# Second layer norm as a pipeline two blocks deep, with attention's first loads and the first expert rows reordered

## Chip, cores and metric

The kernel runs on one NeuronCore of one Trainium2 chip. The metric is the device time in microseconds of one execution. The engines have their own instruction queues and meet only in semaphores: TensorE (PE; its weight loads are PEld), VectorE (DVE), ScalarE (ACT), GpSimd (POOL) and SyncE (SP), which here issues nearly all transfers.

## The reference

One block of a vision transformer over 64 images of 14 x 14 = 196 tokens, 12544 rows of 256 channels:

```
h = patches(x) @ W.T + b
h = h + attention(layernorm(h))        # 16 heads, relative positions (Transformer-XL shift)
h = h + ffn(layernorm(h))              # shared network (hidden 1024) + 8 experts (hidden 512)

z = xf @ proj_w.T + proj_b             # xf = layernorm(h), one row per token
s = sigmoid(z) + expert_bias           # two experts per token, weights normalised
# each expert keeps its CAP best tokens; h_e = gelu(x @ fc1.T + b) @ fc2.T + b
```

The change touches no arithmetic. The part that matters most is the second `layernorm` with the router's logits `z`, and the splitting of each float32 value into a bfloat16 high half and a bfloat16 rest (low half), since the networks multiply with three products of halves.

## The kernel before

Five stages follow one another, each in `with stage(nc)`, which clears its semaphores on GpSimd and meets all engines at its end: `project` (tokens, first layer norm, q, k, v), `attend`, `normalise_rows` (second layer norm and logits), `shared_network` (which also routes, and scatters the rows to the experts' places), and `expert_networks`.

**`attend`** handles the 64 images in pairs. A slot is one quad of heads of one image (256 slots, 4 per image); a position (`position(i, r, c)`) is half a slot. Each engine runs its list of positions. TensorE computes the scores for the row maxima six slots ahead (`stage_s`, `LAG` = 6), then, once the maxima are back, the exponents' arguments (`stage_e`) and the products with the values (`stage_v`). The operands are stacked in `L`, `U`, `K`, double-buffered by pair. `load_stacks(n, u, m)` issues eight transfers (7 of 196 KB and one of 98 KB) for half of the heads, `load_key_rows(u)` three for constant rows, `load_tokens` three, `load_h0` one. Rows 96 and 97 of `L` and `U` take the maxima: VectorE copies them to `mrow` (L894), SyncE stores them with four transfers (L713). Row 98 of `K` and `U` is the corner row, which VectorE sets with memsets (L847, L849) under the semaphore `corners`; the key rows' last two (96, 97) lie in the same memset, so SyncE waits for `corners` before `load_key_rows`. SyncE's order at the start is a plain list (below, "the change"), and its loop over positions, with the first copy of the maxima, comes after it.

**`normalise_rows`** has 25 blocks of 512 rows (the last has 256), four tiles of 128 rows in each. Per block: load `hin` (L1166); VectorE takes `bn_stats` (L1257) and `bn_aggr` (L1263) per tile; ScalarE the deviation `std` (L1210); VectorE `rstd` (L1266) and the normalised rows `xf` (L1271, four instructions); ScalarE the high half `xs` (L1220); GpSimd the low half (L1237); SyncE stores both (L1185). TensorE turns `xf` (L1308) into `psT`; ScalarE copies it to `xT` (L1223); TensorE makes the logits `psZ` (L1294, four products), ScalarE copies them (`zT`, L1215), TensorE turns them back (`psB`, L1301) and VectorE adds the bias (`z`, L1277). `hin`, `xf` and `xs` have two buffers, everything else one. The order per engine is that of `position(n, u)`: VectorE does moments, reciprocal and normalise of block n+2, then the bias of block n; ScalarE does deviation of n+2, logits of n+1, high half and turned copy of n+2. The first networks' weights are split in the same stage at block 2: four ScalarE copies in one go (L1202, L1203), four GpSimd subtractions in one go (L1241, L1243).

**`shared_network`** and **`expert_networks`** run steps of 512 rows. Their input comes by transposing loads (`dma_start_transpose`) into `xT`; SyncE issues them. GpSimd sends rows to `scratch_xe` with indirect transfers (L1507), done before the last shared steps. The experts' first two transposing loads (`load_rows(0, 0)`, `load_rows(1, 1)`, L1971) are the first thing of their stage.

Of the kernel before, what the change touches and what calls it, by code (L numbers as in the profile page):

```python
# [12 lines left out]
ALU = mybir.AluOpType  # L13
# [517 lines left out]
def attend(nc, d):  # L531
# [8 lines left out]
    with stage(nc) as ctx:  # L540
# [53 lines left out]
        keys_in = [semaphore(nc, ctx, f"p2_key_rows_loaded{u}") for u in range(2)]  # L594
        zeroed = semaphore(nc, ctx, "p2_zero_ready")
# [34 lines left out]
        with nc.Block() as block:  # L630
            @block.sync
            def _(sp):
# [30 lines left out]
                def load_key_rows(u):  # L663
# [4 lines left out]
                    sp.dma_start(K[u][STACK:ROWS], table[3 * DK:3 * DK + 2]).then_inc(keys_in[u], 16)  # L668
# [23 lines left out]
                load_h0(1, 1)  # L692
# [9 lines left out]
                def position(i, r, c):  # L702
# [139 lines left out]
            def _(dve):  # L842
                for s in (chosen, s_max, mch, mrow_ok, nrm, num_ok, h1_ok):
                    s.open(dve)
                for u in range(2):
                    for n, (dst, column, value) in enumerate(((K[u], TILE, 1.0), (U[u], TILE - 1, NEVER))):
                        nc.vector.memset(dst[STACK:CORNER], 0.0).then_inc(corners, 1)  # L847
                        dve.wait_ge(corners, 4 * u + 2 * n + 1)
                        nc.vector.memset(dst[STACK:CORNER, :, column:PAIR:S], value).then_inc(corners, 1)  # L849
# [67 lines left out]
            def _(pe):  # L917
# [3 lines left out]
                pe.wait_ge(keys_in[0], 16 * 3)  # L921

                def stage_s(s, q, g, u, c, n):
# [3 lines left out]
                    if isinstance(s, int) and s == 2 * QUADS and c == 0:  # L927
                        pe.wait_ge(keys_in[1], 16 * 3)
# [24 lines left out]
                def stage_e(s, k, q, g, u, c):  # L953
# [3 lines left out]
                    if isinstance(s, int) and s == 0 and c == 0:  # L957
                        pe.wait_ge(made_v32, 4)
                        pe.wait_ge(setup, 16 * 2)
# [1305 lines left out]
```

## Time and profile before

| | us |
|---|---|
| median of 3 runs | 3303.82 (3302.6 to 3304.65) |
| profiled execution, its time | 3310.55 |
| its span, first to last instruction | 3308.8 |
| TensorE busy | 3017.7 (91%) |
| VectorE busy | 2365.4 (71%) |
| GpSimd busy | 1909.7 (58%) |
| ScalarE busy | 1632.1 (49%) |
| mean granted clock of TensorE | 0.952 of 2.4 GHz |

All times in the text are microseconds from the span's first instruction, of this one execution. By stage: `project` until about 640, `attend` from 652 to 1924, the second layer norm from 1931 to 2090, the shared network from 2092 to 2632, the experts from 2638 to the end. In a timeline row, the bracket gives the idle time of that engine ahead of the instruction and what ended it; `x4` is the number of instructions merged, and the second number then reaches from the first one's start to the last one's end. SPq rows are the issue of transfers, not their flight. "To landing" is from issue to completion.

### The profile page before, as it was taken

How to read it: one execution, taken by the hardware profiler on the slowest of the kernel's cores; microseconds unless marked ns; L12 is line 12 of the kernel's file. 1: busy time of each engine (PE TensorE's matmuls, PEld its weight loads, DVE VectorE, ACT ScalarE, POOL GpSimd, SP SyncE). 2: the span in 40 equal slices, each digit the busy share in tenths (PEclk: the TensorE clock that was granted, in tenths of full speed). 3: DMA queues.
4: the chain of work that ended last, by engine and by line, in shares of the span. 5: the costliest groups of instructions: out<-in, count | busy, mean ns of one | idle time of the engine just before them, and what ended most of it. 6: DMA issues, size and time to landing. Idle time of an engine off the chain costs nothing. (4 is left out here: it accounts for less than half of the span.)

```text
span 3308.8 us, 84550 instructions
## 1 busy us (share of the span) xinstructions
PE 3017.7 (91%) x32742; PEld 2307.4 (70%) x32827; DVE 2365.4 (71%) x5616; ACT 1632.1 (49%) x3331; POOL 1909.7 (58%) x2093
## 2 busy tenths in 40 slices
PE   6998889479999999999999947799999899999998
PEld 6787778358887888888888722476666666666665
DVE  5788788568888888888888747786333367777775
ACT  4666666326665666666666635434444322222221
POOL 2555555326666666666666634546677256666666
PEclk9999999759999999999999969899999999999999
DMA  5665666455666556665566436323675344787432
GB/s 162 185 207 184 199 194 207 132 118 149 168 163 161 153 145 167 165 167 152 149 163 164 122 118 203 110 64 84 167 175 168 95 85 71 109 116 109 74 55 39
DMA packets 594619, 464.66 MB, mean 140 GB/s; under 512 B 289385, under 2 KB 571549, under 8 KB 593780
## 3 DMA queue, kind: packets, MB, share of 16 engines
q1 hardware_dynamic: 549528, 430.82, 49.9%
q0 software_dynamic: 44736, 29.00, 5.2%
q8 instruction: 235, 3.85, 0.5%
q14 instruction: 120, 0.98, 0.1%
HBM read 230.00 MB, written 212.77 MB: 134 GB/s over the span
## 5 line engine op out<-in xcount | busy, mean ns | idle before, releaser
L2014 POOL DMA_INDIRECT out<-ex_y,ex_rows x248 | 412.6, 1664 | 302.7 <-DVE ex_y L2117 240.5
L872 DVE TENSOR_REDUCE p_mx<-p_psS 98x2 f32<-98x390 f32 (+1 forms) x1024 | 527.4, 557 | 0.0
L818 ACT ACTIVATE p_after<-p_psF 98x392 f32<-98x392 f32 x512 | 254.9, 498 | 479.1 <-PE p_psF L964 479.0
L821 ACT ACTIVATE p_probs<-p_psE 98x392 f32<-98x392 f32 x1024 | 449.0, 495 | 0.0
L866 DVE COPY_PREDICATED p_psS<-p_later,p_psD 98x196 f32<-98x196 uint32 x1024 | 330.6, 362 | 116.0 <-PE p_psS L950 107.5
L767 POOL TENSOR_SCALAR_AFFINE_SELECT p_after<-p_after 98x392 f32<-98x392 f32 x512 | 273.6, 534 | 238.9 <-ACT p_after L818 238.8
L771 POOL TENSOR_SCALAR_AFFINE_SELECT p_probs<-p_probs 98x392 f32<-98x392 f32 x512 | 273.8, 535 | 85.5 <-ACT p_probs L821 79.8
L987 PE MATMUL p_psO<-p_probs,p_v 98*32 98x196 f32 x4096 | 279.4, 345 | 2.1 <-POOL p_probs L771 2.1
L1531 ACT ACTIVATE sh_g<-sh_psG,sh_first_b 128x512 f32<-128x512 f32 (+1 forms) x200 | 135.7, 679 | 286.3 <-PE sh_psG L104 275.4
L1507 POOL DMA_INDIRECT scratch_xe<-sh_xs,sh_sidx x196 | 202.3, 1032 | 74.4 <-issue 55.0
L104 PE MATMUL sh_psG<-sh_xT,sh_first_w1h 128*128 128x512 bf16 (+1 forms) x776 | 231.3, 379 | 13.1 <-DMA sh_blk<-in_blk 11.5
L934 PE MATMUL p_psD<-p_K,p_U 96*98 96x98 bf16 (+1 forms) x2048 | 187.6, 215 | 37.7 <-DVE p_later L853 30.3
L104 PE MATMUL sh_psY<-sh_first_w2h,sh_gh 128*128 128x256 bf16 x784 | 214.4, 274 | 0.1
L104 PE MATMUL sh_psY<-sh_first_w2h,sh_gl 128*128 128x256 bf16 x784 | 214.4, 273 | 0.0
L104 PE MATMUL sh_psY<-sh_first_w2l,sh_gh 128*128 128x256 bf16 x784 | 214.4, 273 | 0.0
L934 PEld LDWEIGHTS p_psD<-p_K,p_U 96*98 96x98 bf16 x2048 | 160.0, 128 | 75.0 <-DVE p_later L853 30.4
L2051 ACT ACTIVATE ex_g<-ex_psG,ex_first_b 128x512 f32<-128x512 f32 (+1 forms) x128 | 85.6, 669 | 253.5 <-PE ex_psG L104 253.5
L964 PE MATMUL p_psF<-p_U,p_K 98*98 98x98 bf16 x2048 | 180.2, 211 | 25.7 <-DMA p_U<-p_mrow 25.5
L104 PE MATMUL p_psH<-p_wh,p_xh 128*112 128x256 bf16 x672 | 185.4, 276 | 16.9 <-DVE p_xl L353 16.9
L2051 ACT ACTIVATE ex_g<-ex_psG,ex_b 128x512 f32<-128x512 f32 (+1 forms) x128 | 85.6, 669 | 230.0 <-PE ex_psG L104 230.0
L441 POOL TENSOR_TENSOR p_st<-p_k,p_st 128x784 bf16<-128x784 f32 x32 | 56.1, 1753 | 236.4 <-ACT p_st L327 236.4
L104 PE MATMUL p_psH<-p_wl,p_xh 128*112 128x256 bf16 x672 | 185.2, 276 | 0.0
(293 smaller groups left out, 9309.0 us busy)
## 6 DMA issues: line engine op xcount, KB each, us to landing
scratch_stack<-p_st SPq DMA_DIRECT2D x64, 784.0 KB
p_L<-scratch_stack SPq DMA_DIRECT2D x192, 196.0 KB, 4.3
p_U<-scratch_stack SPq DMA_DIRECT2D x192, 196.0 KB, 4.5
scratch_xe<-p_zero SPq DMA_DIRECT2D x32, 1152.0 KB, 6.0
p_x<-in_x SPq DMA_DIRECT2D x16, 1344.0 KB, 10.7
p_x<-in_x SPq DMA_DIRECT2D x16, 1008.0 KB, 8.9
p_K<-scratch_stack SPq DMA_DIRECT2D x64, 196.0 KB, 4.0
p_vraw<-scratch_v SPq DMA_DIRECT2D x32, 392.0 KB
```

The costliest lines, as they stand in the source:

```text
L104: last = nc.tensor.matmul(out, a, b, start=start and k == 0, stop=stop and k == len(todo) - 1)
L767: nc.gpsimd.affine_select(after[c][:], after[c][:], pattern=[[0, 4], [-1, TILE]], compare_op=ALU.is_ge, fill=nothing, base=-2, channel_mul ...
L771: nc.gpsimd.affine_select(diagonal, diagonal, pattern=[[0, 4], [1, TILE]], compare_op=ALU.is_ge, fill=nothing, base=0, channel_multiplier= ...
L818: act.activation(after[c][:].rearrange("p h t -> p (h t)"), psF[:, 0:4 * TILE], ACT.Exp, scale=DK ** -0.5).then_inc(p_ok.sem, 1)
L821: act.activation(probs[c][:, b, :], psE[:, b, 0:PAIR], ACT.Exp, scale=DK ** -0.5).then_inc(p_ok.sem, 1)
L866: nc.vector.copy_predicated(own[:, :, c * TILE:(c + 1) * TILE], later[:].unsqueeze(1).broadcast_to([TILE, 2, TILE]), upper).then_inc(chose ...
L872: nc.vector.tensor_reduce(mx[g1][:, c, 4 * q1 + 2 * b:4 * q1 + 2 * b + 2], own, AX.X, ALU.max).then_inc(s_max.sem, 1)
L934: last = nc.tensor.matmul(psD[:, j * TILE:j * TILE + wide], U[u][0:STACK, h][:, mid], K[u][0:STACK, h][:, mid.start + 1:mid.start + 1 + wi ...
L964: last = nc.tensor.matmul(psF[:, j * TILE:(j + 1) * TILE], K[u][0:ROWS, h][:, mid], U[u][0:ROWS, h][:, mid], start=True, stop=True)
L987: nc.tensor.matmul(psO[32 * j:32 * j + 32, 0:S], v32[u][:, 2 * g + c, 4 * q + j, :], probs[c][:, j // 2, (j % 2) * S:(j % 2 + 1) * S], sta ...
L1507: nc.gpsimd.indirect_dma_start(out=sent_rows(d), out_offset=bass.IndirectOffsetOnAxis(ap=sidx[:, n * BLOCK + t, k:k + 1], axis=0), in_=xs[ ...
L2014: nc.gpsimd.indirect_dma_start(out=d["out"], out_offset=bass.IndirectOffsetOnAxis(ap=rows[w][0:height, at:at + 1], axis=0), in_=y[u][0:hei ...
```

## The change

Three parts.

1. `attend`: the corner rows are set by GpSimd, ahead of its other memsets. The key rows' last two are a transfer of their own, `load_key_ends`, with its own semaphore, waited for by `stage_e` only. SyncE no longer waits for corners ahead of the first key rows. Of the second pair, the key ends, the second half of the stacks, the tokens and h0 are issued after the first image's maxima.
2. `normalise_rows`: `hin` has four buffers, the small tiles and the PSUM tiles two. Each engine's order is written out: VectorE normalise(n), moments(n+2), reciprocals(n+1), bias(n-3); ScalarE high half(n), turned copy(n), deviation(n+2), logits(n-1); TensorE turned rows(n), logits(n-1), turned logits(n-2). The weights' high halves come one per block in blocks 2 to 5; the low halves are cut in eight, one each behind blocks 6, 8, ..., 20.
3. `shared_network` issues the experts' first two transposing loads, into a tile that is now allocated earlier (`Weights.xT`), before the store of its last step, and waits for them at its end; `expert_networks` no longer issues them.

```diff
 # attend, SyncE
-                    sp.dma_start(K[u][STACK:ROWS], table[3 * DK:3 * DK + 2]).then_inc(keys_in[u], 16)
+                def load_key_ends(u):
+                    sp.dma_start(K[u][STACK:ROWS], d["keyrows"][3 * DK:3 * DK + 2]).then_inc(key_ends_in[u], 16)
...
                 load_stacks(0, 0, 0)
-                sp.wait_ge(corners, 2)
                 load_key_rows(0)
                 load_stacks(0, 0, 1)
                 load_tokens(0, 0)
+                sp.wait_ge(corners, 2)
+                load_key_ends(0)
                 for dst, name in ((wo, "wo"), (bo, "bo")):
                     sp.dma_start(dst[:], d[name]).then_inc(setup, 16)
                 load_h0(0, 0)
                 load_stacks(1, 1, 0)
+                load_key_rows(1)
                 sp.wait_ge(corners, 8)
-                load_key_rows(1)
-                load_stacks(1, 1, 1)
-                load_tokens(1, 1)
-                load_h0(1, 1)
...
                                                      mrow[g1][HEADS * part:HEADS * (part + 1), :]).then_inc(m_in.sems[g1], 16)
+                        if k == -1:
+                            load_key_ends(1)
+                            load_stacks(1, 1, 1)
+                            load_tokens(1, 1)
+                            load_h0(1, 1)
 # attend, GpSimd (removed from VectorE, same loop)
+                for u in range(2):
+                    for n, (dst, column, value) in enumerate(((K[u], TILE, 1.0), (U[u], TILE - 1, NEVER))):
+                        nc.gpsimd.memset(dst[STACK:CORNER], 0.0).then_inc(corners, 1)
+                        pool.wait_ge(corners, 4 * u + 2 * n + 1)
+                        nc.gpsimd.memset(dst[STACK:CORNER, :, column:PAIR:S], value).then_inc(corners, 1)
+                        pool.wait_ge(corners, 4 * u + 2 * n + 2)
 # attend, TensorE
-                pe.wait_ge(keys_in[0], 16 * 3)
+                pe.wait_ge(keys_in[0], 16 * 2)
...
                     if isinstance(s, int) and s == 0 and c == 0:
+                        pe.wait_ge(key_ends_in[0], 16)
 # normalise_rows, SyncE
+                load(0)
+                load(1)
                 for dst, name in ((ident, "ident"), (wz, "proj_w"), (bz, "proj_b")):
                     sp.dma_start(dst[:], d[name]).then_inc(setup, 16)
+                load(2)
+                load(3)
 # normalise_rows, ScalarE
+                deviation(0)
+                deviation(1)
+                for n in range(BLOCKS + 1):
+                    if n < BLOCKS:
+                        high_half(n)
+                        turned_rows(n)
+                    if n + 2 < BLOCKS:
+                        deviation(n + 2)
+                    if n:
+                        logits(n - 1)
+                    if 2 <= n < 2 + len(hi_parts):
+                        if n == 2:
+                            act.wait_ge(w_in, 16 * 4 * len(networks))
+                        hi, raw = hi_parts[n - 2]
+                        act.activation(hi[:], raw[:], ACT.Copy).then_inc(wh_ok, 1)
 # normalise_rows, GpSimd, behind the low half of block n
+                    if 6 <= n < 6 + 2 * len(lo_parts) and n % 2 == 0:
+                        k, lo, raw, hi = lo_parts[(n - 6) // 2]
+                        pool.wait_ge(wh_ok, k + 1)
+                        nc.gpsimd.tensor_tensor(lo, raw, hi, ALU.subtract)
 # normalise_rows, VectorE
+                def normalise(n):
+                    here, u = tiles_in(n), n % 2
+                    dve.wait_ge(mv_ok.sem, mv_ok.at(n))
+                    dve.wait_ge(rstd_ok.sem, rstd_ok.at(n))
+                    dve.wait_ge(xl_ok.sem, xl_ok.at(n - 2))
+                    dve.wait_ge(t_ok.sem, t_ok.at(n - 2))
...
+                moments(0)
+                moments(1)
+                reciprocals(0)
                 dve.wait_ge(setup, 16 * 3)
...
+                for n in range(BLOCKS + 3):
+                    if n < BLOCKS:
+                        normalise(n)
+                    if n + 2 < BLOCKS:
+                        moments(n + 2)
+                    if n + 1 < BLOCKS:
+                        reciprocals(n + 1)
+                    if n >= 3:
+                        keep_logits(n - 3)
 # normalise_rows, TensorE
+                for n in range(BLOCKS + 2):
+                    if n < BLOCKS:
+                        turn_rows(n)
+                    if 1 <= n < BLOCKS + 1:
+                        logits(n - 1)
+                    if n >= 2:
+                        turn_logits(n - 2)
 # shared_network, SyncE
+                    if n == steps - 1:
+                        for k in range(steps, steps + 3):
+                            sp.wait_ge(rows_sent[k % 3], sent_before(k))
+                        for v in range(2):
+                            sp.dma_start_transpose(next_rows[v][:], row_halves(d, v * WHOLE, WHOLE)).then_inc(next_in, 16)
                     if known(n, 0, steps):
                         sp.wait_ge(yev_ok.sem, yev_ok.at(n))
...
+                sp.wait_ge(next_in, 32)
 # expert_networks, SyncE
-                load_rows(0, 0)
-                load_rows(1, 1)
                 load_table(0, 0)
```

## Rows read from the trace of the kernel before

**Rows 1.** Windows: us; busy PE, PEld, DVE, ACT, POOL; PE clock; DMA share; GB/s.

```profile
652.00:703.00 51.00, 19.86 (x144) 14.59 (x145) 35.04 (x69) 1.51 (x2) 6.91 (x10) 0.50 0.93 207
656.00:700.00 44.00, 19.50 (x140) 14.22 (x140) 32.28 (x67) 0.23 (x1) 4.70 (x5) 0.50 1.01 223
1925.00:2093.00 168.00, 95.66 (x394) 40.04 (x394) 104.36 (x349) 74.74 (x108) 64.65 (x30) 0.80 0.54 176
1976.00:2083.00 107.00, 77.17 (x322) 31.28 (x323) 78.23 (x278) 52.89 (x82) 42.33 (x21) 0.90 0.61 193
2626.00:2643.00 17.00, 5.53 (x49) 4.67 (x48) 1.95 (x3) 0.00 (x0) 0.00 (x0) 0.71 0.39 101
```

**Rows 2.** Timeline, opening of attention: start us, us, engine, line, tile.

```profile
652.05 1.84 POOL L745 MEMSET p_v<- 98x1024 f32 x2
...
652.77 2.67 DVE L847 MEMSET p_K<- 3x3136 uint32 x1 [16.16 <-issue]
...
666.65 0.57 PE L934 MATMUL p_psD<-p_K,p_U 96*98 96x98 bf16 x4 [30.30 <-DVE p_later L853]
...
688.67 0.24 DVE L894 COPY p_mrow<-p_psM 32x196 bf16<-32x196 bf16 x1
...
691.80 4.00 SPq L713 DMA_DIRECT2D p_L<-p_mrow  x2
...
702.63 0.57 PE L964 MATMUL p_psF<-p_U,p_K 98*98 98x98 bf16 x4 [9.31 <-DMA p_U<-p_mrow]
```

**Rows 3.** DMA issues from 664.5 to 665: KB each, us to landing.

```profile
p_U<-scratch_stack SPq DMA_DIRECT2D x1, 196.0 KB, 8.0
```

**Rows 4.** Tile views p_hin (two lines) and p_mrow (last line).

```profile
L1271 DVE TENSOR_SCALAR p_xf<-p_hin,p_mv,p_rstd x98: 399/402/3919, 1940.7 to 2083.5; 128x256 f32<-128x256 f32 x98
...
DMA to landing us min/median/max: 3.2/3.9/4.9
...
DMA to landing us min/median/max: 1.7/2.7/8.6
```

**Rows 5.** Timeline, start of the second layer norm.

```profile
1930.85 0.95 SPq L1166 DMA_DIRECT2D p_hin<-scratch_h  x2
...
1936.78 1.41 DVE L1257 BATCH_NORM_STATS2 p_stats<-p_hin 128x6 f32<-128x256 f32 x4 [5.57 <-DMA p_bz<-in_proj_b]
...
1940.65 1.38 DVE L1271 TENSOR_SCALAR p_xf<-p_hin,p_mv,p_rstd 128x256 f32<-128x256 f32 x4
```

**Rows 6.** Timeline, one block of the layer norm in its rhythm.

```profile
2001.25 1.39 DVE L1257 BATCH_NORM_STATS2 p_stats<-p_hin 128x6 f32<-128x256 f32 x4
...
2001.68 1.04 ACT L1220 ACTIVATE p_xs<-p_xf 128x1024 bf16<-128x1024 f32 x1
...
2002.80 2.12 POOL L1237 TENSOR_TENSOR p_xs<-p_xf,p_xs 128x1024 bf16<-128x1024 f32 x1 [2.69 <-ACT p_xs L1220]
...
2004.06 1.98 DVE L1271 TENSOR_SCALAR p_xf<-p_hin,p_mv,p_rstd 128x256 f32<-128x256 f32 x4
...
2006.06 1.39 DVE L1257 BATCH_NORM_STATS2 p_stats<-p_hin 128x6 f32<-128x256 f32 x4
```

**Rows 7.** Timeline, the weights' low halves on GpSimd.

```profile
1962.44 4.05 POOL L1243 TENSOR_TENSOR sh_first_w2l<-p_sh_raw,sh_first_w2h 128x2048 bf16<-128x2048 f32 x1
...
1962.73 10.29 DVE L1271 TENSOR_SCALAR p_xf<-p_hin,p_mv,p_rstd 128x256 f32<-128x256 f32 x4 [0.29 <-DVE p_rstd L1266]
```

**Rows 8.** Timeline, TensorE in the layer norm's first blocks.

```profile
1945.19 3.58 PE L1294 MATMUL p_psZ<-p_xT,p_wz 128*8 128x512 f32 x4 [1.11 <-ACT p_xT L1223]
...
1948.70 1.97 PE L1308 MATMUL p_psT<-p_ident,p_xf 128*128 128x128 f32 x8
```

**Rows 9.** Timeline, from the shared network to the experts.

```profile
2626.75 5.71 SPq L1436 DMA_DIRECT2D out<-sh_y  x2
...
2637.91 4.12 SPq L1971 DMA_TRANSPOSE ex_xT<-scratch_xe  x2
...
2642.23 0.14 PEld L104 LDWEIGHTS ex_psG<-ex_xT,ex_first_w1h 128*128 128x128 bf16 x2 [11.34 <-issue]
```

More of the change, by code:

```diff
@@ L594, in attend @@
         keys_in = [semaphore(nc, ctx, f"p2_key_rows_loaded{u}") for u in range(2)]
+        key_ends_in = [semaphore(nc, ctx, f"p2_key_end_rows_loaded{u}") for u in range(2)]
         zeroed = semaphore(nc, ctx, "p2_zero_ready")
@@ L1148, in normalise_rows @@
         w_in, wh_ok = plain("weights_loaded"), plain("weights_hi")
-        passed = {e: plain("passed_" + e) for e in ("sp", "dve", "pe")}
         def rows_of(n):
             return bass.ds(n * WHOLE, tiles_in(n) * GROUP)
-        def positions(eng, position):
-            for n in range(-2, BLOCKS):
-                position(n, n % 2)
+        hi_parts = [(x.w1h, raw[0]) for x, raw in zip(networks, raws)] + [(x.w2h, raw[1]) for x, raw in zip(networks, raws)]
+        lo_parts = []
+        for k, (hi, raw) in enumerate(hi_parts):
+            lo = (networks[k % 2].w1l, networks[k % 2].w2l)[k // 2]
+            middle = raw.shape[1] // 2
+            lo_parts += [(k, lo[:, at], raw[:, at], hi[:, at]) for at in (slice(0, middle), slice(middle, raw.shape[1]))]
         with nc.Block() as block:
@@ L1280, in _, with moments @@
-                positions(dve, position)
+                def moments(n):
+                    here, u = tiles_in(n), n % 2
+                    dve.wait_ge(h_in[n % 4], 16 * (n // 4 + 1))
+                    for t in range(here):
+                        last = nc.vector.bn_stats(stats[u][:, t, :], hin[n % 4][:, t, :])
+                    last.then_inc(stats_ok.sem, 1)
+                    dve.wait_ge(stats_ok.sem, stats_ok.at(n))
+                    dve.wait_ge(std_ok.sem, std_ok.at(n - 2))
+                    for t in range(here):
+                        last = nc.vector.bn_aggr(mv[u][:, t, :], stats[u][:, t, :])
+                    last.then_inc(mv_ok.sem, 1)
@@ new lines, in reciprocals @@
+                def reciprocals(n):
+                    here, u = tiles_in(n), n % 2
+                    dve.wait_ge(std_ok.sem, std_ok.at(n))
+                    nc.vector.reciprocal(rstd[u][:, 0:here], std[u][:, 0:here]).then_inc(rstd_ok.sem, 1)
+                def normalise(n):
+                    here, u = tiles_in(n), n % 2
+                    dve.wait_ge(mv_ok.sem, mv_ok.at(n))
+                    dve.wait_ge(rstd_ok.sem, rstd_ok.at(n))
+                    dve.wait_ge(xl_ok.sem, xl_ok.at(n - 2))
+                    dve.wait_ge(t_ok.sem, t_ok.at(n - 2))
+                    for t in range(here):
+                        last = nc.vector.tensor_scalar(xf[u][:, t, :], hin[n % 4][:, t, :], mv[u][:, t, 0:1], rstd[u][:, t:t + 1],
+                                                       ALU.subtract, ALU.mult)
+                    last.then_inc(xf_ok.sem, 1)
@@ L1312, in _, with turn_rows @@
-                positions(pe, position)
-def shared_network(nc, d, ready, scores):
+                def turn_rows(n):
+                    u = n % 2
+                    pe.wait_ge(xf_ok.sem, xf_ok.at(n))
+                    pe.wait_ge(xT_ok.sem, xT_ok.at(n - 2))
+                    for h in range(2):
+                        for t in range(tiles_in(n)):
+                            last = nc.tensor.transpose(psT[u][:, h, t * GROUP:(t + 1) * GROUP], xf[u][:, t, h * 128:(h + 1) * 128],
+                                                       ident[:])
+                    last.then_inc(t_ok.sem, 1)
@@ new lines, in logits, with turn_logits @@
+                def logits(n):
+                    cols, u = tiles_in(n) * GROUP, n % 2
+                    pe.wait_ge(xT_ok.sem, xT_ok.at(n))
+                    pe.wait_ge(zT_ok.sem, zT_ok.at(n - 2))
+                    for h in range(2):
+                        last = nc.tensor.matmul(psZ[u][:, 0:cols], wz[:, h, :], xT[u][:, h, 0:cols], start=(h == 0), stop=(h == 1))
+                    last.then_inc(z_ok.sem, 1)
+                def turn_logits(n):
+                    u = n % 2
+                    pe.wait_ge(zT_ok.sem, zT_ok.at(n))
+                    pe.wait_ge(zw_ok.sem, zw_ok.at(n - 2))
+                    for t in range(tiles_in(n)):
+                        last = nc.tensor.transpose(psB[u][:, t, :], zT[u][:, t * GROUP:(t + 1) * GROUP], ident[0:EXPERTS, 0:EXPERTS])
+                    last.then_inc(zz_ok.sem, 1)
@@ L1893, in transfers @@
             return Transfers(nc, ctx, weights + x, per)
-        xT = [sb(f"xT{u}", [128, 4, WHOLE], BF16) for u in range(2)]
+        xT = ready.xT
         raw1, raw2 = sb("raw1", [128, 2, hidden]), sb("raw2", [128, chunks, C])
```

172 lines of the change are left out of this document (56 added, 116 removed).

## The prediction

> **What bounds the kernel now.** I read the stage-by-stage windows first, since a share over the whole span mixes stages with different limits. In attention and in the feed-forward networks TensorE is nearly always busy and nothing in the change touches their steady work. What the change touches are three short places where TensorE is not the bound: the opening of attention, the second layer norm, and the hand-over from the shared network to the experts [rows 1]. Between them they hold 236 us, and TensorE works for 121 of these.
>
> Opening of attention: the timeline shows TensorE's first product at 666.65, released by VectorE, which from 652.77 until just before that has worked through four pairs of corner memsets (13 to 14 us, the large ones 2.67 each). Later the row maxima are ready at 688.67, but SyncE issues their first copy only at 691.80, needs 4 us for two, and TensorE then sits 9.31 us until the last copy lands [rows 2]. The transfer engines are full there (share 1.01 at 223 GB/s from 656 to 700): the maxima queue behind loads of the second image pair, which TensorE does not want yet [rows 1].
>
> Layer norm: one block of 512 rows takes 2006.06 - 2001.25 = 4.81 us, and no engine is full: VectorE 78.2, ScalarE 52.9, GpSimd 42.3, TensorE 77.2 of 107 us in 21 blocks [rows 1, 6]. The chain is normalise (VectorE), high half and turned copy, then deviation (ScalarE, in that order), reciprocal, normalise. VectorE's moments lie beside ScalarE, but the deviation queues behind two copies. So a wait across engines sets the rhythm. From the first to the last pass of normalise it is 142.8 us; less the last block's own 0.9, 24 intervals take 141.9, or 5.91 each, 1.1 above the clean period [rows 4]. Two things make up that 1.1. The weights' low halves keep GpSimd busy without a break, and a normalise of four passes then takes 10.29 us instead of about 1.4 [rows 5, 7]. And TensorE's logits sometimes run at half the granted clock (3.58 us for a block) and are in the loop [rows 8].
>
> Expert hand-over: the first transposing loads are issued at 2637.91, and TensorE is released by them at 2642.23 [rows 9].
>
> **Attention's opening.** The eight memsets move to GpSimd, so VectorE starts on masks that were asked for at 652. What ends TensorE's first wait is then the key rows. A slice issued eight loads (1.5 MB) behind them landed at 664.58 + 8.0 = 672.6 [rows 3]; at 223 GB/s that is 6.7 us, so they land near 665.9, and allowing for overlap at the tail 665.6. Gain 1.0; bounds 0 and 3. On GpSimd a memset of 1024 elements takes 0.92 us [rows 2], so 3136 words take about 2.9 and at worst (6272 elements unpacked) 5.7; four pairs end between 665 and 677. Behind them on GpSimd's queue stand the zero and value memsets, wanted by TensorE only at 692, and on SyncE's queue the wait for all eight, which it reaches after some 26 more issues, past 670. Both are covered, so I cost them at nothing; past 688 each us would be paid in full.
>
> The second gain is larger. Two end rows, half the stack loads, the tokens and h0 of the second pair (2.76 MB) now follow the maxima in the queue. At 223 GB/s the queue is empty 12 us earlier, at about 687 instead of 700. The maxima are ready at 688.7 - 1.0 = 687.7; four issues of 0.5 to 0.6 us, the last landing 2.7 us after its issue [rows 4], put them at 692.3. TensorE's seventh score step ends at 693.3 - 1.0 = 692.3 too. So the first E product moves from 702.63 to about 692.5: 10.1 us for the whole place. The moved loads are wanted four slots (about 18 us) later, at 710, and land by 702. Bounds: 7 (the maxima meet a leftover queue of 3 us) and 11.
>
> **Layer norm.** Start: moments no longer wait for the constants. The rows issued at 1930.85 land 3.9 us later, at 1934.8 [rows 4, 5]. The chain from there to the first normalise was 1940.65 - 1936.78 = 3.9 us; the second block's moments fill VectorE meanwhile, until 1938.7, and with a reciprocal behind them normalise starts at 1938.9. Gain 1.75.
>
> Period: moments and deviation run two blocks ahead, so the loop through ScalarE is open. VectorE's own work is 78.2 / 21 = 3.7 us a block, TensorE's 77.2 / 21 = 3.7, ScalarE's 2.5, GpSimd's 2.0 [rows 1]. I don't take 3.7, because of a coupling that the rows show. The normalise that starts at 2004.06, while GpSimd subtracts until 2004.92, ends 1.12 after that subtraction; beside four GpSimd instructions in a row each of its four passes waited for one [rows 6, 7]. In the new order GpSimd's subtraction starts 0.05 + 1.12 after normalise ends and takes 2.12, so it ends at +3.3; VectorE comes back to normalise at 3.7 - 1.4 = +2.3, is held until +3.3, and finishes 1.12 later: 4.4 us a block. 24 intervals: 105.6.
>
> Weights: the low halves are now eight pieces behind every second block. A large one takes half of 4.05, so 2.0 us, and holds three of the four passes once more: +1.7. A small one, 1.1 us, costs +0.7. Together 4 x 1.7 + 4 x 0.7 = 9.6. Their ScalarE parts (blocks 2 to 5) fit: 1024 elements take 1.04 [rows 6], 2048 then about 1.9, and 2.5 + 1.9 = 4.4.
>
> Clock: at the low level a block costs TensorE 3.58 + 1.97 plus a small transpose, about 6.1 us [rows 8]. The first blocks run there until the clock rises: 2. Later dips (granted 0.90 now) partly vanish in 0.7 us of slack a block: 4. Sum 121.2 against 141.9, so 20.7, with the start 22.5. Between large weight pieces the share of TensorE falls to some 60%, so more dips are possible there; that is in the range.
>
> The pages on this: the Trainium skill (SBUF — State Buffer, Who interferes with whom) calls the shared port pair of VectorE and GpSimd an exclusive lock, "Issue order, not op shape, decides who blocks". The rows agree for the case that GpSimd came first. By the same rule a normalise that starts first would hold GpSimd instead, and the 4.4 would fall to 3.7; that is a rival below.
>
> **Experts.** The two transposing loads move ahead of the last store of the shared network. On SyncE they take 4.12 us [rows 9], in the gap between the issues of the last two stores: the row that holds both runs from 2626.75 to 2632.46, some 0.4 us each, so the gap is 2627.2 to 2632.1; cover 0.8 us, and if they took 4 us each the store would be 3 us late. GpSimd scatters nothing any more (0.00 busy) [rows 1], so the wait for the scatters is free. The first load lands 4.3 us after issue, so both land by 2634, when the store's also lands. TensorE then starts at 2638 instead of 2642.2: gain 4, bounds 1 and 4.5.
>
> **Sum.** 10 + 22.5 + 4 = 36.5 us. Profiled span 3308.8 - 36.5 = 3272; its execution took 3310.55, the runs' median is 3303.82, 6.7 less, and the same difference taken from the median gives 3267.
>
> **Rivals.**
> (a) Forecast: lock-coupled period of 4.4. 3267. Chance 0.58.
> (b) Normalise comes first. If ScalarE is late by more than 1.2 us (weights, low clock), VectorE passes unhindered and GpSimd follows in the next moments; if that phase holds, the period is 3.7: 17 us less, 3250. Against it: ScalarE has nothing queued when normalise ends. 0.17.
> (c) Half clock throughout: 24 x 6.1 = 146.4, so the layer norm gains nothing (4.5 lost, 1.75 won) and 14 - 3 remain: 3293. The rows speak against it, since 0.90 is granted at a busy share of 0.72 and this share rises. The Trainium skill (TensorE: Matmul & The Clock Gate, What's actually happening) says that "activity releases the throttle", which points the same way. 0.08.
> (d) Only the layer norm pays: the attention loads that were moved are late in their new place and the last store is delayed; 3 us of 14 stay: 3278. 0.12.
> (e) Slower: corner rows on GpSimd. If its memset on three partitions is not packed and takes a fixed multiple of VectorE's 2.67 us [rows 2], the wait for all eight holds SyncE and with it the maxima. It decides from (688 - 652) / 4 = 9 us a pair, and eats all gains from (688 + 37 - 652) / 4 = 18 us; at 20 us a pair the kernel takes 3311. Against it: 0.92 us for 1024 elements. 0.03.
> (f) The change does nothing measurable, the gains being given back at a later wait: 3303. 0.02.
>
> Range: (b) and the good ends of the others give 3248; (a) with attention 7, experts 1 and half of the blocks at the low clock gives 3288. A measurement of this kernel tells about 0.2% (6.6 us) from no change. Faster 0.95, the same 0.02, slower 0.03.
>
> **What would show it.** Attention: VectorE free at about 657, first product at 665 to 666, the wait on the maxima under 1 us instead of 9.31. Layer norm: 1939 to the last normalise at about 2060; normalise near 1.98 us or more beside each subtraction; period 4.4. If it is 3.7, (b) holds; if logits take 3.58 in most blocks, (c). Experts: no transposing load at the start of the stage, TensorE's wait there about 7 us instead of 11.34. The forecast is wrong if ScalarE's waits (logits before the next high half) rather than the lock set the period, or if the moved loads block SyncE.

## The result, and the profile after

The changed kernel takes 3270.32 us in the median of 4 runs (3264.71 to 3276.84), the one before, run again beside it, 3304.24 (3302.6 to 3311.64): ratio 0.9894, 95% interval 0.9869 to 0.9918. That is 33.9 us less, where 36.5 had been forecast (3267). The profiled execution of after took 3272.42, its span is 3270.7; against the span of before it is 38.1 shorter.

Four marks that both traces have divide these 38.1. Up to the layer norm's first load (1930.85 before, 1919.63 after) 11.2 are gained; from there to the shared network's first product 24.8 (169.0 to 144.2); from there to the experts' first product 3.3; from there to the end 1.2 are lost.

Windows of after, with the columns of [rows 1]: opening of attention (twice), layer norm in its rhythm:

```profile
652.00:693.00 41.00, 19.28 (x141) 14.22 (x142) 23.53 (x58) 1.51 (x2) 29.32 (x18) 0.50 0.84 190
656.00:687.00 31.00, 14.38 (x105) 10.71 (x105) 18.26 (x45) 0.23 (x1) 25.51 (x18) 0.50 1.02 225
1967.00:2042.00 75.00, 60.01 (x245) 25.09 (x244) 74.16 (x215) 41.85 (x60) 42.78 (x22) 0.84 0.64 200
```

What leads up to the first numerator product now takes 41 us instead of 51. The transfer engines are still full until 687 (1.02), but not beyond (0.28 from 687 to 690). In the layer norm VectorE went from 78.2 of 107 us to 74.2 of 75: it has become the engine that is never free, though part of that is time in which it is held, as the next rows show.

Timeline of after, opening of attention (the rows of before are [rows 2]):

```profile
652.19 5.32 POOL L751 MEMSET p_K<- 3x6272 bf16 x1 [11.95 <-POOLq L51]
...
656.68 0.90 DVE L858 CAST p_ident<-p_ident 98x98 bf16<-98x98 f32 x1 [20.06 <-DMA p_never<-in_never]
...
666.21 0.54 PE L941 MATMUL p_psD<-p_K,p_U 96*98 96x98 bf16 x4 [29.85 <-DMA p_K<-in_keyrows]
...
674.57 0.23 POOL L753 MEMSET p_U<- 3x32 bf16 x1
...
688.53 0.24 DVE L901 COPY p_mrow<-p_psM 32x196 bf16<-32x196 bf16 x1
...
688.86 1.19 SPq L714 DMA_DIRECT2D p_L<-p_mrow  x2
690.09 1.22 SPq L714 DMA_DIRECT2D p_U<-p_mrow  x2
...
692.97 0.53 PE L974 MATMUL p_psF<-p_U,p_K 98*98 98x98 bf16 x4
```

The last row has no bracket: TensorE waits for nothing there, where it waited 9.31 for the maxima. Their issue follows VectorE's copy by 0.33 us (start to start) instead of 3.13, and two issues take 1.2 instead of 4.00. The large memsets take 5.32 on GpSimd, twice VectorE's 2.67, and the last corner is done at 674.8; SyncE, which waits for all eight memsets, gets there at 678.6.

Timeline of after, layer norm: VectorE's normalise (L1293) against GpSimd's low half (L1257) and weight pieces (L1261), with TensorE's logits (L1338):

```profile
1923.53 1.41 DVE L1273 BATCH_NORM_STATS2 p_stats<-p_hin 128x6 f32<-128x256 f32 x4 [3.43 <-DMA p_hin<-scratch_h]
...
1927.41 1.38 DVE L1293 TENSOR_SCALAR p_xf<-p_hin,p_mv,p_rstd 128x256 f32<-128x256 f32 x4 [0.19 <-DVE p_rstd L1284]
...
1960.64 5.07 DVE L1293 TENSOR_SCALAR p_xf<-p_hin,p_mv,p_rstd 128x256 f32<-128x256 f32 x4
1961.32 2.12 POOL L1257 TENSOR_TENSOR p_xs<-p_xf,p_xs 128x1024 bf16<-128x1024 f32 x1 [3.68 <-ACT p_xs L1219]
1963.40 2.16 POOL L1261 TENSOR_TENSOR sh_first_w1l<-p_sh_raw,sh_first_w1h 128x1024 bf16<-128x1024 f32 x1
1965.77 1.97 PE L1329 MATMUL p_psT<-p_ident,p_xf 128*128 128x128 f32 x8 [3.52 <-DVE p_xf L1293]
1966.88 2.12 POOL L1257 TENSOR_TENSOR p_xs<-p_xf,p_xs 128x1024 bf16<-128x1024 f32 x1 [1.32 <-ACT p_xs L1219]
1967.60 2.53 DVE L1293 TENSOR_SCALAR p_xf<-p_hin,p_mv,p_rstd 128x256 f32<-128x256 f32 x4
1967.67 3.58 PE L1338 MATMUL p_psZ<-p_xT,p_wz 128*8 128x512 f32 x4
...
1971.29 0.59 ACT L1231 ACTIVATE p_zT<-p_psZ 8x512 f32<-8x512 f32 x1 [2.30 <-PE p_psZ L1338]
1971.78 1.04 ACT L1219 ACTIVATE p_xs<-p_xf 128x1024 bf16<-128x1024 f32 x1
1972.01 3.19 DVE L1293 TENSOR_SCALAR p_xf<-p_hin,p_mv,p_rstd 128x256 f32<-128x256 f32 x4
...
1972.89 2.16 POOL L1257 TENSOR_TENSOR p_xs<-p_xf,p_xs 128x1024 bf16<-128x1024 f32 x1 [3.89 <-ACT p_xs L1219]
...
1977.09 3.31 DVE L1293 TENSOR_SCALAR p_xf<-p_hin,p_mv,p_rstd 128x256 f32<-128x256 f32 x4
```

From 1967.60 to 1972.01 is one period of the plain kind, 4.41. Its normalise starts inside a subtraction of GpSimd that ends at 1969.00 and itself ends at 1970.13, 1.13 later: one pass was held, three ran behind it. The block at 1960.64 met the subtraction and a large weight piece one after the other: 5.07 for four passes that take 1.38 when nothing stands against them (1927.41). The interval from 1972.01 to 1977.09 is 5.08, although the next weight piece starts only at 1975.01, when the normalise is nearly done; the two ScalarE rows ahead of it say why ("Why the forecast came out").

Timeline of after, hand-over to the experts ([rows 9] before):

```profile
2590.42 0.37 SPq L1480 DMA_DIRECT2D out<-sh_y  x1
2590.91 5.62 SPq L1512 DMA_TRANSPOSE ex_xT<-scratch_xe  x2
2594.98 0.69 DVE L1822 TENSOR_TENSOR sh_y<-sh_psY,sh_h 128x512 f32<-128x512 f32 x1 [4.05 <-PE sh_psY L104]
2596.64 0.51 SPq L1480 DMA_DIRECT2D out<-sh_y  x1
2602.90 0.38 SPq L2016 DMA_DIRECT2D ex_table<-scratch_xe  x1
2603.29 1.03 PE L104 MATMUL ex_psG<-ex_xT,ex_first_w1h 128*128 128x512 bf16 x2 [8.45 <-DVEq L2167]
```

The last store's data are ready at 2595.67, its issue comes at 2596.64, 0.97 late behind the transposing loads. TensorE starts 0.4 us after the experts' stage opens, where it used to wait for its rows there.

### The profile page after: what moved, and what is told of

Same layout as the page of the kernel before. It is cut to its first block and busy times, and to the rows that moved or that the text cites. A ratio compares the mean times of both kernels' runs of the same rounds, so it can differ in the third digit from the quotient of the medians.

```text
span 3270.7 us, 84643 instructions
## 1 busy us (share of the span) xinstructions
PE 3018.4 (92%) x32827; PEld 2307.2 (71%) x32827; DVE 2372.0 (73%) x5608; ACT 1635.2 (50%) x3331; POOL 1934.6 (59%) x2105
```

## The experiments

### Each part by itself

The three parts of the change lie in three functions, so each was put alone on the kernel before. No further diff is needed: part 1, 2 or 3 of the diff above.

> The kernel before with only the attention part of the change (corner memsets on GpSimd, first key rows ahead of the corners, the second pair's loads behind the maxima). If the trace comparison is right that this part gave 11.2 us by the start of the layer norm, of which 9.7 were there at the first numerator product and stay, this kernel takes 3304 - 11 = 3293 us (ratio 0.9967), its first numerator product starts near 693 us of the span, and the layer norm and the experts run as before. If part of the gain in the layer norm of the whole change hangs on attention ending early (another clock, other DMA traffic), it shows as a difference between this gain plus that of the layer norm alone and the 34 us of the whole. My prediction had 10 us here.

> The kernel before with only the layer norm written as a pipeline two blocks deep (the later stages still load their own rows as before). By the comparison of the traces the stretch from its first load to the shared network's first product falls from 169.0 to 144.2 us: 3304 - 25 = 3279 us (ratio 0.9925). My prediction had 22.5 us. If the early load of expert rows were what shortened this stretch's end, the gain would be under 22.

> The kernel before with only the first expert rows' transposing loads issued ahead of the shared network's last store. TensorE's wait for the first expert rows should fall from 11.3 us to some 8.5 (8.72 in the whole change), so 3304 - 2.5 to 3 = 3301 us (ratio 0.9992); my prediction had 4. If it were worth nothing because the transfer itself only starts later, the wait stays at 11 and the time at 3304.

| | median us | ratio to before, 95% |
|---|---|---|
| attention alone | 3294.56 (10 runs) | 0.9971 (0.9946 to 0.9995) |
| layer norm alone | 3283.39 (8 runs) | 0.9934 (0.9914 to 0.9954) |
| experts alone | 3306.04 (10 runs) | 1.0006 (0.9985 to 1.0027) |

By these ratios, in us of 3303, the first two are 9.6 and 21.8, together 31.4; by the same measure the whole change is 35.0 and, timed again (below), 41.6. By the medians they are 8.2 and 19.3, and the whole change 33.9 and 37.5. Each of these numbers has an interval of 7 to 8 us on either side, so they add up within it, but a few us of interplay would not show here. The traces are sharper: the layer norm's stretch is as long alone as in after (below). The experts' part can't be told from zero by its time. Its trace shows TensorE's wait at 9.13 instead of 11.34. From VectorE's last result of the shared network to the experts' first product 10.4 to 10.7 us pass in the three profiles without this part (before, attention alone, layer norm alone), and 7.6 to 8.5 in the nine with it. So it is worth 2 to 3 us, and only the traces say so.

Timeline of attention alone, its first score product and first numerator product:

```profile
663.77 0.54 PE L941 MATMUL p_psD<-p_K,p_U 96*98 96x98 bf16 x4 [29.80 <-DMA p_K<-in_keyrows]
...
690.98 0.53 PE L974 MATMUL p_psF<-p_U,p_K 98*98 98x98 bf16 x4
```

Timeline of experts alone, the experts' first product:

```profile
2632.25 1.01 PE L104 MATMUL ex_psG<-ex_xT,ex_first_w1h 128*128 128x512 bf16 x2 [9.13 <-DVEq L2126]
```

From the first score product to the first numerator product attention alone needs 27.2 us; the kernels with the old order need 36.0 (before) and 35.3. The new layer norm takes 144.3 from its first load to the shared network's first product when it is alone (1933.65 to 2077.95) and 144.2 in after. The old one is not so even: 169.0 in before, 166.5 in attention alone, 162.9 in experts alone. The 24.8 of the pair of traces was the best case; 19 to 25 is what the layer norm gives.

### Attention: the queue or the memsets

```diff
                 load_key_rows(1)
                 sp.wait_ge(corners, 8)
+                load_key_ends(1)
+                load_stacks(1, 1, 1)
+                load_tokens(1, 1)
+                load_h0(1, 1)
...
-                        if k == -1:
-                            load_key_ends(1)
-                            load_stacks(1, 1, 1)
-                            load_tokens(1, 1)
-                            load_h0(1, 1)
```

> The kernel after, but the second pair's key end rows, half stacks, tokens and h0 are issued where they were before, ahead of the maxima, and wait for all corners as before. If the time in the opening comes from keeping these DMAs off the SP queue and the DMA engines while the maxima's transfers wait, the first numerator product goes back from 693 to 700 to 703 us and the kernel is about 7 to 10 us slower than after. If it came from the corner memsets and VectorE's earlier start instead, the first numerator product stays within 2 us of 693.

Timeline of this kernel, maxima to first numerator product:

```profile
687.94 4.86 SPq L676 DMA_DIRECT2D p_vnext<-scratch_v  x1
691.77 0.24 DVE L900 COPY p_mrow<-p_psM 32x196 bf16<-32x196 bf16 x1
...
695.42 4.30 SPq L718 DMA_DIRECT2D p_L<-p_mrow  x2
...
706.61 0.57 PE L973 MATMUL p_psF<-p_U,p_K 98*98 98x98 bf16 x4 [10.20 <-DMA p_U<-p_mrow]
```

Its first score product is at 669.33, so from there it is 37.3 us instead of 26.8: 10.5 lost, the wait of 10.20 back, and the issue is 3.65 us behind the copy, since SyncE is still issuing loads when the maxima are ready. How much of the loss is SyncE's own queue and how much that of the transfer engines is not told apart. The whole of the second gain comes from keeping those loads out of the queue. The memsets alone give only the earlier first product: it comes 12.6 us after the stage's first stack load with the new order (653.57 to 666.21 in after) and 13.5 with the old one (651.05 to 664.52 in layer norm alone). The time of the whole kernel, 3273.16 in 3 runs, doesn't settle anything by itself: it is 3 us above after's median, and the intervals reach 8 us (after) and 13 us (this kernel) to either side.

### Attention: where the cover of the memsets ends

```diff
+                        nc.gpsimd.memset(dst[STACK:CORNER], 0.0).then_inc(again, 1)
+                        pool.wait_ge(again, 2 * u + n + 1)
                         nc.gpsimd.memset(dst[STACK:CORNER], 0.0).then_inc(corners, 1)
```

> The kernel after, but GpSimd clears each of the four corner tiles twice: 4 x 5.3 = 21 us more on its queue, so its corners are done near 696 us instead of 675, and v's constants and GpSimd's first value copies near 698 instead of 677. My prediction called the memsets free until GpSimd passes 688 us, and every microsecond after that paid in full. By that the first numerator product moves from 693 to about 700 or later and the time rises by 7 to 12 us. If the cover were longer (nothing waits for the key ends until much later), the first numerator product stays at 693; if GpSimd's memsets hold VectorE beside them, the maxima come later by more than GpSimd's own delay allows.

Timeline of this kernel:

```profile
684.96 0.24 DVE L904 COPY p_mrow<-p_psM 32x196 bf16<-32x196 bf16 x1
...
691.99 0.23 POOL L756 MEMSET p_U<- 3x32 bf16 x1
...
692.66 1.19 SPq L715 DMA_DIRECT2D p_L<-p_mrow  x2
```

The corners are done at 692.22 and SyncE, which waits for all eight, issues the maxima 0.44 later, though they had been ready since 684.96. The first numerator product comes 34.8 us after the first score product instead of 26.8 (661.53 to 696.37): 8.1 lost, of which 7.3 are the time from maxima to corners. The prediction's rule (free until the maxima are ready, then every microsecond in full) holds, and so does the place of rival (e); its price was not there, since one pair takes 11.0 us here only because each large memset is done twice, and 5.6 in after. VectorE's copies and maxima take the same 0.83 and 1.03 us a pair beside the memsets as without them. The time of the whole, 3276.32 in 3 runs (ratio 0.9903, 0.9869 to 0.9938), is 6 us above after's median, which by itself is within the noise.

### Layer norm: what sets 4.41 us

GpSimd subtracts one tile of four. Three quarters of the low halves are left out, so its time is not one that a right kernel could have.

```diff
-                    nc.gpsimd.tensor_tensor(xs[u][:, 0:here, 1, :], xf[u][:, 0:here], xs[u][:, 0:here, 0, :], ALU.subtract)
+                    nc.gpsimd.tensor_tensor(xs[u][:, 0:1, 1, :], xf[u][:, 0:1], xs[u][:, 0:1, 0, :], ALU.subtract)
```

> The kernel after, but GpSimd subtracts the low half of only one tile in four of a block (the other three low halves are left zero, which leaves out part of the computation). GpSimd's 2.13 us a block fall to about 0.55. Theory A (the period is the loop of normalise, high half, low half that holds the next normalise): a normal block falls from 4.41 to about 3.3 to 3.8 us, its normalise from 2.52 to about 1.4, and 24 intervals from 117.5 to about 92 to 100. Theory B (TensorE's or ScalarE's own work sets it): the normalise is short, but the period stays at 4.2 to 4.4 and VectorE waits at it instead.

Timeline of this kernel, one block:

```profile
1971.54 0.67 POOL L1261 TENSOR_TENSOR p_xs<-p_xf,p_xs 128x256 bf16<-128x256 f32 x1 [2.29 <-ACT p_xs L1220]
...
1972.26 1.38 DVE L1297 TENSOR_SCALAR p_xf<-p_hin,p_mv,p_rstd 128x256 f32<-128x256 f32 x4
1973.56 1.40 DVE L1277 BATCH_NORM_STATS2 p_stats<-p_hin 128x6 f32<-128x256 f32 x4
```

A normal block takes 3.27 us (VectorE's own work and nothing else), its normalise 1.38, and the 24 intervals 92.3 instead of 117.5 (the kernel 3237.45 us, 2 runs). Neither TensorE nor ScalarE stands in the way at 3.27. The lock-coupled loop sets the period.

### Layer norm: the price of the weights' low halves

The eight pieces on GpSimd are left out (the weights' low halves stay zero).

```diff
-                        nc.gpsimd.tensor_tensor(lo, raw, hi, ALU.subtract)
```

> The kernel after without the eight subtractions that make the low halves of the first weights on GpSimd (they are left zero: part of the computation is left out). My prediction priced them at 9.6 us over the 24 intervals (four large at 1.7, four small at 0.7). The trace of after has the blocks beside large pieces at about 7.0 instead of 4.41 or 5.1. If the pieces are what makes those blocks long, the 24 intervals fall from 117.5 to 106 to 109 us; if the long blocks come from the clock dips or late loads, 117 stays.

24 intervals take 106.9 us (the kernel 3253.67, 2 runs), and from the ninth on, past the loads and ScalarE's copies of the weights, fourteen in a row lie between 4.40 and 4.42. So the pieces, with all that they bring about, cost 10.6 (117.5 in after; 117.3 in its second profile). Windows of this kernel, in the same columns:

```profile
1967.00:1987.00 20.00, 15.31 (x74) 6.42 (x72) 19.73 (x64) 13.06 (x20) 10.64 (x5) 1.00 0.76 244
1987.00:2007.00 20.00, 14.21 (x73) 6.77 (x74) 19.79 (x64) 12.81 (x19) 8.61 (x5) 1.00 0.74 235
```

The clock is whole here; in after it is 0.84 over the same part. The dips behind the first blocks belong to the pieces: from the eighth block on after has six stretches at the low level and this kernel none. The one that begins at 1964.4 (granted 1.00 before, 0.50 behind) falls into the 3.52 us in which TensorE stood still before 1965.77, and its next logits took 3.58. So the 10.6 hold two things, the normalise that a piece holds and the dips, and this experiment takes both away at once.

### Layer norm: the halves in two pieces

Each block's high and low halves are made in two pieces of two tiles, `xf_ok` and `x_hi` counting twice per block.

```diff
-                    for t in range(here):
-                        last = nc.vector.tensor_scalar(...)
-                    last.then_inc(xf_ok.sem, 1)
+                    for a, b, by in pieces(n):          # (0, 2, 1), (2, here, 1)
+                        for t in range(a, b):
+                            last = nc.vector.tensor_scalar(...)
+                        last.then_inc(xf_ok.sem, by)
```

> The kernel after, but each block's high half (ScalarE) and low half (GpSimd) are made in two pieces of two tiles, the first as soon as two tiles are normalised. Theory A (the period of 4.41 us is the loop: four normalise passes end, 1.06 us of ScalarE, 2.13 us of GpSimd during which VectorE's next normalise is held, the passes that remain): the first piece's 0.55 us of ScalarE then lies under the last two passes, GpSimd is done about 2.1 us after the last pass instead of 3.3, VectorE's other work (1.95 us) still fits before it, and a normal block takes 3.4 to 3.9 us, its normalise 1.4 to 1.9 us instead of 2.52; the 117.5 us from the first to the last normalise fall to about 102 to 106, the time to 3255 to 3259. Theory B (TensorE at the low clock, with 3.6 to 4.1 us of its own work a block, or ScalarE with 3.0 us in a chain, sets the period): the blocks stay at 4.2 us or more and the time is within 5 us of the kernel after.

3261.58 us (4 runs), ratio 0.9863 (0.9828 to 0.9897). From the layer norm's first load to the shared network's first product 132.1 instead of 144.2; 24 intervals 105.9 instead of 117.5, theory A's upper end; the time lies 3 us above its 3255 to 3259. Timeline of this kernel:

```profile
1987.02 1.67 DVE L1306 TENSOR_SCALAR p_xf<-p_hin,p_mv,p_rstd 128x256 f32<-128x256 f32 x4
...
1988.62 1.13 ACT L1227 ACTIVATE p_xs<-p_xf 128x512 bf16<-128x512 f32 x2
1989.31 2.27 POOL L1268 TENSOR_TENSOR p_xs<-p_xf,p_xs 128x512 bf16<-128x512 f32 x2 [1.75 <-ACT p_xs L1227]
1990.57 2.33 DVE L1306 TENSOR_SCALAR p_xf<-p_hin,p_mv,p_rstd 128x256 f32<-128x256 f32 x2
```

Plain blocks take 3.54 to 3.55. GpSimd starts 0.6 us after the normalise ends instead of 1.17 (ScalarE is late: it has the logits' copy ahead of the first piece), and still meets the next normalise. Blocks with a weight piece take up to 6.6.

### The weights' low halves on VectorE, and after once more

```diff
 # gpsimd
-                    if 6 <= n < 6 + 2 * len(lo_parts) and n % 2 == 0:
-                        k, lo, raw, hi = lo_parts[(n - 6) // 2]
-                        pool.wait_ge(wh_ok, k + 1)
-                        nc.gpsimd.tensor_tensor(lo, raw, hi, ALU.subtract)
 # vector, behind keep_logits(n - 3)
+                        nc.vector.tensor_tensor(lo, raw, hi, ALU.subtract)
 # attend, gpsimd
-                        nc.gpsimd.memset(dst[STACK:CORNER], 0.0)
+                        nc.gpsimd.memset(dst[STACK:CORNER].bitcast(mybir.dt.uint32), 0)
```

This comes on top of the two pieces.

> The kernel with the halves in two pieces (3262 us), with the eight subtractions for the weights' low halves moved from GpSimd to VectorE behind its other work of a block, and GpSimd's corner memsets written as 32-bit words. Theory A (a piece on GpSimd costs by holding VectorE's normalise for its own length, 1.2 or 2.2 us; on VectorE it costs its own time and nothing is held): at 1.3 to 1.4 us for a piece of 1024 elements and 0.7 for one of 512 the eight add 8 us instead of the 12 to 14 that they add now, the 24 intervals go from 107 to 101 to 104 us, and the time to 3257. Theory B (GpSimd's low halves hold VectorE's subtraction just as they hold the normalise, since it lies in the same stretch): nothing gained, 107 or more. The corner memsets: as words they should take 2.7 us each as VectorE's did, or stay at 5.3 if GpSimd is bound by something else than the count of elements; either way the first numerator product does not move, since the maxima and not the corners come last there.

> The kernel after itself, unchanged, beside the next one on one chip, to have a time for the two to be compared by: 3270 us, the layer norm's stretch from its first load to the shared network's first product 144 to 146 us as in every kernel that has this layer norm, and its 24 intervals 117 to 118 us.

On one chip: after 3264.46 us (6 runs, 3255.08 to 3272.43; ratio 0.9874, 0.9849 to 0.9900), this kernel 3249.29 (5 runs, 3247.20 to 3254.68; ratio 0.9838, 0.9813 to 0.9863). It beats both kernels: its slowest run is below after's fastest. Load to product 130.0 us, 24 intervals 103.6, in theory A's range. Its profiled span, 3247.6, is 22.7 below that of after in the same batch (3270.3), more than the 14.0 of the layer norm; the rest is not in places that the edit touches (7.2 of it lies in the steady part of attention). Timeline of this kernel:

```profile
651.64 2.71 POOL L751 MEMSET p_K<- 3x3136 uint32 x1 [11.68 <-POOLq L51]
...
692.81 0.53 PE L974 MATMUL p_psF<-p_U,p_K 98*98 98x98 bf16 x4
...
1989.34 3.37 POOL L1268 TENSOR_TENSOR p_xs<-p_xf,p_xs 128x512 bf16<-128x512 f32 x2 [1.75 <-ACT p_xs L1227]
...
1990.49 1.22 DVE L1328 TENSOR_TENSOR sh_first_w2l<-p_sh_raw,sh_first_w2h 128x1024 bf16<-128x1024 f32 x1
1991.62 2.21 DVE L1302 TENSOR_SCALAR p_xf<-p_hin,p_mv,p_rstd 128x256 f32<-128x256 f32 x4
...
2007.53 2.27 POOL L1268 TENSOR_TENSOR p_xs<-p_xf,p_xs 128x512 bf16<-128x512 f32 x2 [1.75 <-ACT p_xs L1227]
...
2008.68 1.67 DVE L1328 TENSOR_TENSOR ex_first_w2l<-p_ex_raw,ex_first_w2h 128x512 bf16<-128x512 f32 x1
2010.27 1.37 DVE L1302 TENSOR_SCALAR p_xf<-p_hin,p_mv,p_rstd 128x256 f32<-128x256 f32 x4
```

Theory B had a point: VectorE's subtraction and GpSimd's exclude each other. At 2008.68 VectorE was held by GpSimd's second piece; at 1990.49 it ran its 1024 elements in 1.22, and GpSimd's two pieces took 3.37 instead of 2.27. Of the eight pieces two went the first way, held themselves and with a free normalise behind them (1.37). Six went the second way: the piece ran free, GpSimd's low half waited for it, and then held one or two passes of the next normalise (2.21 at 1991.62). So theory A's picture, that on VectorE nothing is held, is not what happened, though its sum came out: it pays 2.3 us against the two pieces alone (105.9 to 103.6).

## Why the forecast came out

**Attention, 10 us forecast.** Measured 9.7 up to the first numerator product (702.63 to 692.97), 9.6 by the ratio of attention alone (8.2 by its median). Each step came where it was put: VectorE free at 657.6, first product at 666.21 released by the key rows, the queue of transfers empty at about 687, the wait of 9.31 gone. One figure was low: a large memset on GpSimd was taken at 2.9 (5.7 at worst) and takes 5.32. It cost nothing, as the cover reaches to 688.

**Layer norm, 22.5 us forecast.** The start gained 2.0 (1.75 forecast): the first normalise comes 7.8 us after the first load instead of 9.8. The period was right, 4.41 for 4.4. The sum for the 24 intervals was still 3.7 too long, 121.2 against 117.5. Without the pieces it should be 105.6 + 2 + 4 = 111.6, and it is 106.9. In that kernel intervals 3 to 8, with the low clock at first and ScalarE's copies of the weights, are together 3.8 us above 4.41 each, where the sum had 2; the first interval and the last two (3.26, 3.63, 3.48) are 2.9 below, which the sum did not have; and behind the first blocks no dip of the clock comes at all. The pieces add 10.6, and this holds the dips that they cause.

**The step that failed is the clock term, "later dips (granted 0.90 now) partly vanish in 0.7 us of slack a block: 4".** The old dips do not partly vanish, they are gone; new ones come with the pieces, and are in their price: 10.6 measured stands against 9.6 + 4 = 13.6. Nor does slack swallow the new ones whole. The logits that start at 1967.67 run at the low clock. ScalarE waits 2.30 us for them, and the high half, next in its order, starts 1.66 us behind its normalise instead of 0.03. So GpSimd subtracts from 1972.89 on, in the midst of the next normalise, which takes 3.19 instead of 2.53, and the interval is 5.08 instead of 4.41. The interval of the dip itself is 4.41, the one behind it pays 0.67. The same happens at 2008.42. What the dips cost in all was not measured by itself, since they also shift the pieces: a large piece behind such a dip leaves intervals of 5.08 and 5.19, the two others make their own block 6.96 and 6.74 and leave the next at 4.41.

In the old order such a dip costs more, as its trace shows. Timeline of before, its logits at the low clock and ScalarE's copy of them:

```profile
2008.49 3.45 PE L1294 MATMUL p_psZ<-p_xT,p_wz 128*8 128x512 f32 x4 [1.31 <-ACT p_xT L1223]
...
2012.45 0.59 ACT L1215 ACTIVATE p_zT<-p_psZ 8x512 f32<-8x512 f32 x1 [3.82 <-PE p_psB L1301]
```

ScalarE waits 3.82 us there and 2.19 in a clean block; the logits took 1.88 in the block before, and the interval is 6.70 instead of 4.81. From the fifth interval on, blocks of 6.3 to 6.8 stand among the clean ones, six in before, four in attention alone and two in experts alone, and they are exactly the intervals behind low-clock logits. Four of them more, at some 1.6 us each, are the 6.1 us between the extremes of 169.0, 166.5 and 162.9 us that the same code took.

Against the gain stands a loss that the sum did not have: from the last normalise to the first product of the next stage 18.9 us instead of 17.3. The blocks come closer at the end, so the last high half queues behind that of the block ahead, and the router's sigmoid ends 9.4 us after the last normalise starts instead of 7.6. But 17.3 is the old order at its best: in attention alone and experts alone low-clock logits fall on this place, and the same old code takes 18.5 and 18.0. So the loss is 1.6 us at most.

**Experts, 4 us forecast.** Measured 2 to 3. Here the step "the gap is 2627.2 to 2632.1; cover 0.8 us" was short: the two transposing loads took 5.62 us to issue instead of 4.12, the last store came 0.97 late, and the stage's end, which waits for that store, moved with it. The prediction had this as its lower case (3 us late at 4 us each), and 5.62 lies between.

**The rivals.** (b), a period of 3.7 because a normalise that comes first holds GpSimd, is refuted by after itself: its condition, ScalarE late by more than 1.2 us, came true with the high half at 1971.78 (1.66 late); at 1972.01 the normalise started 0.88 us ahead of the subtraction, and GpSimd nevertheless took 2.16 (its usual is 2.12), while the normalise needed 3.19. The interval became 5.08, not 3.7. Four passes are four instructions; GpSimd goes in between two of them. The Trainium skill (SBUF — State Buffer, Who interferes with whom) says of the shared port pair "Issue order, not op shape, decides who blocks"; the trace agrees once "issue" is read for one instruction: a single VectorE instruction of 1.22 us did make GpSimd wait 1.1 (the last kernel above).

(c), the low clock throughout, did not come: granted 0.84, and what the dips cost is within the 10.6 of the pieces. The Trainium skill (TensorE: Matmul & The Clock Gate, What's actually happening) says that "activity releases the throttle". Over the whole stretch the busy share does not order the clock here: TensorE was busy for 0.80 of it in after (part of that because it ran at the low clock) against 0.72 before, and the clock was 0.84 against 0.90; without the pieces it was 1.00 at 0.74. The single dip does agree with it: at 1964.4 the clock fell while TensorE stood still. So the share of a stretch, by which the prediction judged (c), is no guide to the clock here.

(d) did not come: the moved loads are in time. (e) needs 9 us a pair and had 5.6.

**The size.** The three terms measured by themselves, 9.6, 21.8 and 2 to 3, give 33 to 34 us; after against its own befores is 33.9 and 37.5 by the medians, 35.0 and 41.6 by the ratios. The forecast of 36.5 lies among them. The mechanisms of the large terms were right, but that the total came so close is in part luck: 3.7 us too much for the intervals stood against up to 1.6 for the tail and 1 to 2 for the experts, and within the intervals the ends made up for the start. The rest of the difference between the two profiles is not the change's. From the first numerator product to the layer norm's first load, where all kernels run the same steady code, the twelve profiles take from 1223.1 to 1241.2 us (1228.2 in before, 1226.7 in after); what varies there was not looked into.

## What to carry to other kernels

When one engine holds another through a shared port, work out the loop with the hold in it: end of the held work, then the steps between, then the holder, then the passes that are left. That sum, 4.4, was met by 4.41 us, and it says what to change: start the holder earlier by giving it the first half of the data as soon as that is there (12 us here), and keep extra work off it. Order a queue by what waits: the loads of a pair that TensorE reaches four slots later cost 10.5 us by standing ahead of four small transfers that everything waited for. And a small part is judged by the stretch of the trace that it touches; 2 us of 3300 stay invisible in ten timed runs.

## What was not expected of the hardware

GpSimd's memset of a 3x6272 bfloat16 tile takes 5.32 us, and of the same bytes as 3x3136 words of 32 bits 2.71, just as VectorE takes 2.67 for them; its time goes by elements, while the two-byte memset written on VectorE appears in the trace already as words. Four passes in a row let GpSimd in between them, while one long instruction of VectorE made it wait. And two transposing loads cost SyncE 4.12 us of issue at the start of the experts' stage, and 5.62 (6.23 in experts alone) beside the last steps of the shared network.
